# Constant bf16 products on TensorE at its waits, in a one-core adaLN, linear-attention and expert block

### What does this kernel compute?

```python
mod = (silu(c) @ wmod).reshape(8, 6, 1, 128)          # sa, ca, ga, sb, cb, gb
h = layernorm(x) * (1 + ca) + sa                      # x is 8 x 1024 x 128
x = x + ga * linear_attention(h)                      # 16 heads of 8, causal: running sums of k v^T and of k
h = layernorm(x) * (1 + cb) + sb
scores = sigmoid(h @ gate_w.T + lb_bias)              # 8 experts, the best 2 of each token
...                                                   # wmean[e]: mean normalised weight over ALL tokens that chose e
out = sum_e where(sel[e], mlp_e(h) * wmean[e], 0) + mlp_shared(h)
x = x + gb * out
```

### What does the change do?

VectorE first fills a constant tile `busy` (128 x 512, bf16) with ones. TensorE multiplies it by itself (128 x 128 by 128 x 512) into PSUM banks whose contents are not in use then: 9, 3, 2, 3, 3 and 4 times at six places of the setup, 3 times after each of the last four drain steps, 5 times ahead of the wait for the routing sums, and 10 times ahead of the up product of the fifth unit (n = 4). Nothing reads the products, and nothing else is altered.

```diff
...
         ident = sb("ident", [P, P])
         ident_b = sb("ident_b", [P, P], BF16)
+        busy = sb("busy", [P, 512], BF16)
         hi_w = sb("hi_w", [P, CPB, P], F32R)
...
         r_loaded = sem("r_loaded")
         w2_loaded = sem("w2_loaded")
         out_stored = sem("out_stored")
-        names = """wT_ps whi_done wlo_done const_ident const_all const_late dve_const gabo_split setup_pe setup_act setup_dve
+        names = """busy_set wT_ps whi_done wlo_done const_ident const_all const_late dve_const gabo_split setup_pe setup_act setup_dve
...
         def _(pe):
             mm = nc.tensor.matmul
 
+            def keep_busy(bank_, k):
+
+                for _ in range(k):
+                    mm(bank_[:], busy[:, 0:P], busy[:], start=True, stop=True)
+
+            pe.wait_ge(s["busy_set"], 1)
+            keep_busy(ps_c[0], 9)
             pe.wait_ge(c_loaded, 32)
             pe.wait_ge(s["const_ident"], 2)
             nc.tensor.transpose(ps_t[:, 0:B], cond_sb[:], ident[0:B, 0:B]).then_inc(s["setup_pe"], 1)
+            keep_busy(ps_c[0], 3)
             pe.wait_ge(s["setup_dve"], 9)
             for k in (0, 1, 3, 4, 5):
                 last = mm(ps_a[:, k * B:(k + 1) * B], wmod_sb[:, ts(k, D)], condT[:, 2, :], start=True, stop=True)
             last.then_inc(s["setup_pe"], 1)
             last = mm(ps_q[0:B, 0:D], condT[:, 2, :], wmod_sb[:, ts(2, D)], start=True, stop=True)
             last.then_inc(s["setup_pe"], 1)
+            keep_busy(ps_c[0], 2)
             pe.wait_ge(s["setup_act"], 3)
 
             def step(b, c):
...
                     project()
 
             step(0, 0)
+            keep_busy(ps_c[0], 3)
             pe.wait_ge(w_loaded, 80)
             pe.wait_ge(s["dve_const"], 1)
             pe.wait_ge(s["setup_dve"], 9)
             step(0, 1)
             pe.wait_ge(r_loaded, 16)
             nc.tensor.transpose(ps_i[:, 384:384 + E], raw_r[:], ident[0:E, 0:E])
+            keep_busy(ps_c[0], 3)
             pe.wait_ge(s["const_all"], 1)
             pe.wait_ge(s["setup_dve"], 14)
             for half, bank_ in enumerate((ps_q, ps_s)):
...
                     last = mm(bank_[:, ts(b, D)], spread[:, 4 * half + b, :], g8[:], start=True, stop=True)
             last.then_inc(s["setup_pe"], 1)
             step(0, 2)
+            keep_busy(ps_c[0], 4)
             pe.wait_ge(s["setup_act"], 4)
             pe.wait_ge(s["woga_done"], 2)
             pe.wait_ge(s["dve_const"], 3)
...
                 if c == 4:
                     pe.wait_ge(s["norm_done"], NCH)
                     expert_weights(ps_c[2], [(2, u) for u in range(SH)])
+                if c >= 4:
+                    pe.wait_ge(s["whi_done"], 1)
+                    keep_busy(ps_c[0], 3)
 
 
             pe.wait_ge(s["const_late"], 1)
...
                 wait_count(pe, "silu_done", n - 1)
                 three(ps_g[j % 2][:], gw_hi[:, u, :], gw_lo[:, u, :], x_hi, x_lo, True, True)\
                     .then_inc(s["g_done"], 1)
+                if isinstance(n, int) and n == 4:
+                    keep_busy(ps_x, 10)
                 wait_count(pe, "hid_done", n - 1)
                 three(ps_u[j % 2][:], uw_hi[:, u, :], uw_lo[:, u, :], x_hi, x_lo, True, True)\
                     .then_inc(s["u_done"], 1)
...
                         choices_T(1, GROUPS - 1, GROUPS)
                     if first_row and i == 1:
 
+                        keep_busy(ps_x, 5)
                         pe.wait_ge(s["router"], ROUTER_OPS)
                         pe.wait_ge(s["selT_done"], 2)
                         mm(ps_m[:, 0:2 * E], ones_f[:], tot[:], start=True, stop=True).then_inc(s["tot_ps"], 1)
...
         def _(dve):
             V = nc.vector
 
+            V.memset(busy[:], 1.0).then_inc(s["busy_set"], 1)
             V.memset(neg1[:], -1.0)
             V.memset(ones_b[:], 1.0)
             V.memset(v_aug[:], 1.0)
```

### What did one profiled run look like?

The page is one execution under the profiler, slowest core; times in us unless marked ns, Lnnn a source line. Parts: engine busy times, 40 slices in busy tenths (PEclk is TensorE's granted clock), DMA queues, the critical chain, the costliest instruction groups (busy, mean ns, idle before and its releaser), DMA issues.

```text
span 507.9 us, 10166 instructions
## 1 busy us (share of the span) xinstructions
PE 473.1 (93%) x2403; PEld 362.1 (71%) x2403; DVE 420.1 (83%) x1079; ACT 318.8 (63%) x918; POOL 345.0 (68%) x430
## 2 busy tenths in 40 slices
PE   3899999999999999999999964789999999999995
PEld 2567777777777777777777753468888888888883
DVE  6599999999999999999999996975666656565573
ACT  2245777777787777777777656346555565555553
POOL 3577788788787888887878845245555656666553
PEclk9999999999999999999999995979999999999998
DMA  4084011101110110011001102413232342323311
GB/s 136 0 221 108 2 43 42 43 3 41 44 38 5 43 43 32 11 44 42 13 32 42 43 3 79 96 34 71 63 85 69 66 92 62 78 56 73 84 40 41
DMA packets 34340, 27.47 MB, mean 54 GB/s; under 512 B 3548, under 2 KB 30071, under 8 KB 34295
## 3 DMA queue, kind: packets, MB, share of 16 engines
q1 hardware_dynamic: 34294, 26.97, 19.6%
HBM read 14.24 MB, written 4.33 MB: 37 GB/s over the span
## 4 chain that ended last, share of the span: by engine, by line
POOL 42%; PE 33%; issue 19%; DVE 2%; DMA 1%; ACT 1%; POOLq 1%; SPq 0%; DVEq 0%
POOL kv L427 24%; POOL rstd L408 7%; POOL lo_w L447 5%; PE ps_q L686 2%; PE ps_q L687 2%; PE ps_q L688 2%; PE ps_a L687 2%; PE ps_c L714 2%; PE ps_a L686 2%; PE ps_s L714 2%; PE ps_s L711 2%; PE ps_a L688 2%; PE ps_t L686 2%; PE ps_s L712 2%; PE ps_t L687 2%
## 5 line engine op out<-in xcount | busy, mean ns | idle before, releaser
L496 POOL TENSOR_TENSOR hid_lo<-hid,hid_hi 128x512 fp32r<-128x512 f32 x80 | 103.4, 1293 | 84.0 <-ACT hid_hi L929 81.1
L568 PE MATMUL ps_c<-kv,tri 128*128 128x384 f32 (+1 forms) x384 | 128.7, 456 | 0.0
L427 POOL TENSOR_TENSOR kv<-qk,v_aug 128x1024 f32<-128x1024 f32 x64 | 126.0, 1969 | 2.2 <-DVE qk L1015 2.2
L1023 DVE TENSOR_TENSOR prod<-ps_c,qk 128x384 f32<-128x384 f32 x192 | 99.2, 546 | 0.2 <-PE ps_c L571 0.2
L568 PEld LDWEIGHTS ps_c<-kv,tri 128*128 128x128 f32 x384 | 64.4, 193 | 30.5 <-issue 12.0
L1066 DVE TENSOR_REDUCE red<-prod 128x144 f32<-128x1152 f32 x64 | 85.3, 1333 | 0.0
L929 ACT ACTIVATE hid_hi<-hid 128x512 fp32r<-128x512 f32 x80 | 50.1, 627 | 6.8 <-DVE hid L1258 5.7
L529 PE MATMUL ps_a<-w_qkv,hT 128*128 128x384 f32 x128 | 53.8, 503 | 0.0
L924 ACT ACTIVATE silu_g<-ps_t 128x512 f32<-128x512 f32 x40 | 23.9, 597 | 41.7 <-PE ps_t L688 41.7
L809 ACT ACTIVATE xn<-x_all,nmr,rstd 128x128 f32<-128x128 f32 x64 | 31.6, 493 | 21.2 <-POOL nmr L413 21.2
L820 ACT ACTIVATE v_aug<-ps_a 128x128 f32<-128x128 f32 x64 | 24.9, 389 | 28.5 <-PE ps_a L529 28.4
(11 more groups left out here) (213 smaller groups left out, 1297.4 us busy)
## 6 DMA issues: line engine op xcount, KB each, us to landing
mask<-choices SPq DMA_DIRECT2D x32, 256.0 KB, 5.7
x_all<-in_L_attn_x_dram SPq DMA_DIRECT2D x8, 512.0 KB, 5.8
h_hi<-hi_w SPq DMA_DIRECT2D x16, 256.0 KB, 2.3
h_lo<-lo_w SPq DMA_DIRECT2D x16, 256.0 KB, 2.4
out_dram<-x_all SPq DMA_DIRECT2D x16, 256.0 KB, 2.3
wmod_sb<-in_L_wmod_dram SPq DMA_DIRECT2D x1, 384.0 KB
gl<-L_ffn_expert_gate_w_dram SPq DMA_DIRECT2D x4, 64.0 KB, 3.9
gl<-n_L_ffn_expert_up_w_dram SPq DMA_DIRECT2D x4, 64.0 KB, 3.1
```

Source lines behind the costliest of these rows:

```text
L427: nc.gpsimd.tensor_tensor(kv[:, c2 % 2, :].rearrange("p (m h d) -> p m h d", h=HEADS, m=HD), k_b.broadcast_to(shape), v_b.broadcast_to(shape),
L496: nc.gpsimd.tensor_tensor(hid_lo[:, j % 2, :], hid[:, j % 2, :], hid_hi[:, j % 2, :].bitcast(F32), ALU.subtract).then_inc(s["lo_done"], 1)
L568: last = mm(ps_c[k][:, 0:w], tri[:], kv[:, c3 % 2, k * BANKW:k * BANKW + w], start=True, stop=True)
L1023: V.tensor_tensor(prod[:, cols].rearrange("p (m x) -> p m x", x=P), ps_c[k][:, 0:BANKW].rearrange("p (m x) -> p m x", x=P), qk[:, c3 % 4, ...
```

### How long did it take before?

| what | value |
|---|---|
| median of 3 runs | 509.26 us |
| profiled execution | 509.59 us, its span 507.9 us |
| busy share | PE 93%, PEld 71%, DVE 83%, ACT 63%, POOL 68% |
| granted TensorE clock, mean | 0.976 |
| the same in stretches | 5 to 28 us: 1.00; 305 to 310 us: 0.63; 310 to 320 us: 0.50; 320 to 330 us: 1.00; 330 to 335 us: 0.52; 335 to 340 us: 0.80; then 1.00 |
| PE idle, 0 to 45 us | 5.5 us ahead of L512, 1.5 ahead of L515, 0.8 ahead of L610, 0.7, 1.3 and 0.6 ahead of L528, 0.2 ahead of L639 |
| PE idle, 305 to 352 us | 4.3 us ahead of L556 (longest 3.8), 2.3 ahead of L613, 2.3 ahead of L686 (once), 2.2 ahead of L752, 0.8 ahead of L714, 0.7 ahead of L729 |

### Faster or slower?

Faster: a run takes 0.5% less time than it did.

Over ten executions each, the changed kernel takes 506.16 us in the median (504.92 to 509.04) against 509.15 us before (507.73 to 509.78). The ratio is 0.995 with a 95% interval of 0.9937 to 0.9963: faster by 2.5 us, and by 1.9 to 3.2 us within the interval. The profiled execution took 505.79 us, 0.4 us under that median, and the one before 509.59 us, 0.4 us above its own, so the spans show more gain (3.8 us) than the runs do.

The account below looks back on a forecast made before the run. The prediction took VectorE's own chain to limit the setup's gain and TensorE to be the bound from the feed-forward start: 509.3 - 3.0 (setup) - 1.2 (feed-forward start), drain 0, = 505.1 us, range 502.0 to 507.6 us.

Parts of the forecast that it names:

- The setup: Setup: TensorE saves 5 to 6 us on its products; VectorE's own chain lets 3.0 us of it arrive.
- Full clock in the whole setup: Setup: inserted products cost nearly nothing at full clock; `spread` saves about 1.9 us, three projections 0.7 each, `kv` 1.6.
- The drain: nothing: Drain: cold inserted products cost about 1 us, given back as first gate and up products find the clock up sooner; 0.
- The clock in the drain: Drain's long wait: three products don't fill 3.8 us, so the clock probably still falls.
- The feed-forward start: Feed-forward start: 15 products keep the clock up; ten products save 2.1 us, GpSimd's low part lets about 1.2 us arrive.
- The rival: Setup clock doesn't rise; inserted products overrun waits by about 2 us there, 1 us in the drain: 511.5 us; slower 0.04.

### Why was the prediction right in direction, and where its sizes missed?

The main cause is TensorE's clock. With the inserted products in its waits it stands at 2.4 GHz over real products that ran at 1.2 GHz before: eight products with `spread` took 1.15 us instead of 2.07, and the fifth unit's up product 0.50 us instead of 0.79. Shown: with all of them at their places but 8 columns wide instead of 512, the kernel took 509.99 us against 509.62 us (ratio 1.0003, 0.9991 to 1.0015). At full width the ratio is 0.995 (0.9937 to 0.9963). With the setup's products alone it was 0.996, with the feed-forward's alone 0.9977, with the drain's alone 1.0009: 2.0 us and 1.2 us gained and 0.5 us given back (an interval that holds zero), 2.7 us together, where the changed kernel gains 2.5 us. The parts don't add up to better than about 1 us: with the setup's and the feed-forward's together the ratio was 0.9928 (0.9913 to 0.9942), 3.7 us, where the two alone give 3.2 us.

- **The time.** Forecast 505.1 us with a range of 502.0 to 507.6 us; measured 506.16 us. The forecast gain of 4.2 us was too large against 2.5 us by the ratio and 3.0 us by the medians; the profiled execution, one of the shorter, shows 3.8 us.
- **The setup: 5 to 6 us saved on TensorE, of which 3.0 us arrive, because VectorE has its own chain.** The mechanism fits the rows, the sizes were too large. On TensorE the named products saved 4.5 us (1.6 at `spread`, 0.7 in each of two projections, 1.6 in the first group of running sums against `kv`, which went from 3.45 to 1.89 us). VectorE's product `qk` of the third chunk was forecast to move by 2.6 us and moved by 1.58 us (25.16 to 23.58 us); the lead grew to 3.11 us by the sixth chunk, when VectorE had used up its idle time, and was 3.18 us at the last group against `kv`. So in the profiled execution 3 us did arrive. In the times the setup's part alone is 2.0 us (1.1 to 3.0). The rows give a reason for the difference: the 3.45 us are from one execution in which the clock rose late. In three kernels with no products of 512 columns in the setup it rose earlier (2.32 to 2.65 us for the same group), and they reached the last group 0.3 to 1.1 us ahead of the kernel before. So a part of the forecast 3.0 us hung on where the clock rose in that one execution; how large it is on average no run shows.
- **Full clock in the whole setup.** That missed. In the profiled execution the clock fell once more: the second projection took 1.49 us, as before, with a granted clock of 0.66 from 15 to 20 us. With the setup's products alone it took 0.81 us, but there the ten products with `wmod_sb` were still at the low level (2.14 us; 1.28 in the changed kernel). The same places hold the clock in one execution and not in another.
- **The drain: nothing.** This is the step that failed. Three products at each place were to cost about 1 us, all of it given back by an earlier rise of the clock. The two groups of three in waits of 0.46 and 0.68 us did cost 1.0 us up to the first gate product: that stretch took 4.8 us in every kernel without them, 5.83 us in the changed kernel and 7.24 us with six products in each group. It was given back only in part. The gate and up products did find the full clock sooner, and by way of ScalarE and GpSimd this returned 0.6 us up to the routing sums. Weight transposes at the low level cost 0.2 us more ahead of the long wait. So the lead was 2.51 us at the sums against 3.18 us at the drain's start: 0.7 us of the forecast is here, in one execution. The runs' times hardly resolve it: the drain's products alone give 1.0009 (0.9998 to 1.002), leaving only them out gives 0.9928 (0.9913 to 0.9942), and six at each place instead of three 0.9935 (0.9912 to 0.9958), no slower than three.
- **The clock in the drain: low, because three products don't fill a wait of 3.8 us.** It was low, but for another reason. It had fallen at about 299 us, ahead of the drain's first inserted product. With the drain's products alone it stayed up through the long wait with three of them (granted clock 1.00 from 305 to 310 us). Here the forecast had the level right by luck.
- **The feed-forward start: 1.2 us.** Right. The fifth unit's up product started at 2.4 GHz, TensorE then waited 0.56 us for GpSimd's low part, and the stretch to the seventh unit's gate product shrank by 1.34 us (5.79 to 4.45 us; 5.17 to 5.95 us in other kernels that start it at the low level). With these 15 products alone the kernel gained 1.2 us (ratio 0.9977, 0.9966 to 0.9988).
- **The rival, slower at 511.5 us through a clock that doesn't rise in the setup.** It rose in every profiled execution with the setup's products: `spread` took 1.15 us for eight instead of 2.07.

The Trainium skill, "TensorE: Matmul & The Clock Gate", section "What's actually happening", says that the array's clock gate passes 1.2 or 2.4 GHz, with no ratio between, and that where the clock changes in a kernel varies from run to run. The rows agree with the two levels: a 512-column product follows the next 0.43 us apart or 0.23 us. They agree with the second too: without any product in the setup the first group against `kv` took 3.45, 2.32 and 2.65 us in three kernels that are alike up to there (but for the fill of the constant tile).

What stays open is why the ten executions spread over 504.92 to 509.04 us. Their mean granted clock goes with it, 0.984 in the shortest and 0.970 in the longest, but only one of them has a profile, so where the clock fell in the long ones isn't known. Nor is the clock all of it: with the setup's products alone, executions with the same mean of 0.965 took 506.11 to 507.84 us.

### What carries over to other kernels?

Look for products that take twice their usual time behind a wait, and ask which engine is the bound from there on: filling the wait pays only as far as the engines behind it can take the gain. At the same places products of 512 columns gained 2.5 us and products of 8 columns nothing. Filler should fit its wait at the low clock too: groups of three fitted into the wait of 3.8 us, but in waits of 0.46 and 0.68 us they cost 1.0 us. Take several executions of the kernel before as well, since the clock changes at different places in them, and a forecast that is read from one of them carries its chance.

### What did the runs show of the hardware?

The granted clock in the records reads 1.00 in the setup of the kernel before, where products took nearly twice their later time (3.45 us against 1.89 us for six): the durations have to be read beside it. The Trainium skill, "TensorE: Matmul & The Clock Gate", section "Seeing it yourself", warns that these records can be unreliable; this trace agrees up to its first group of products against `kv`, at 23.25 us.

A TensorE without idle time was not always at full clock. Before, it had none from 14.45 to 20.15 us, for 3.8 us of it with products of 8 rows by 128 columns, and the projection at 21.76 us was still at the low level (1.49 us; 0.81 later).
